# A two-layer graph network: target flags made once, tables laid out by partition, b_in added on VectorE, and new orders for the walks

## The diff under test

1. The flags of the targets (`pen`, `last`, `next`) are computed once at the start, for all 49 groups in 49 partitions, and written to DRAM. The forward part loads `f_pen` and `f_last` instead of `f_dst` and its own comparisons; the backward part loads `b_next` instead of `b_dst`.
2. The tables of indices (`idx_table`, `put_dram`, `row_dram`) are laid out with one contiguous run for each partition.
3. In the backward part the product of `ones_row` with `b_in_row` on TensorE goes, and VectorE adds `b_in` to the product in PSUM.
4. The lists of the backward walks have other orders and other lags, on all engines.

```diff
-    put_dram = nc.dram_tensor("put_dram", [EG * P, T], I32, kind="Internal").ap()
-    row_dram = nc.dram_tensor("row_dram", [EG * P, 2 * T], F32, kind="Internal").ap()
+    put_dram = nc.dram_tensor("put_dram", [P, EG * T], I32, kind="Internal").ap()
+    row_dram = nc.dram_tensor("row_dram", [P, EG * 2 * T], F32, kind="Internal").ap()
+    pen_dram, last_dram, next_dram = (nc.dram_tensor(n + "_dram", [1, EG * R], F32, kind="Internal").ap()
+                                      for n in ("pen", "last", "next"))
...
-                for i, index in enumerate((src_col, dst_col, next_col)):
-                    sp.dma_start(all_idx[:, i], index.rearrange("(g p) t -> p g t", p=P)).then_inc(idx_all, 16)
+                sp.dma_start(all_idx, idx_table.rearrange("p (i g t) -> p i g t", i=3, t=T)).then_inc(idx_all, 16)
+                sp.dma_start(all_dst, dst_table).then_inc(dst_all, 16)
...
-                    sp.dma_start(f_dst[:, k], dst_row[:, bass.ds(at_r, R + 2)].partition_broadcast(HEADS)).then_inc(f_loaded[k], 16)
...
+                def f_load_flags(a):
+                    s, at_r = a.slot(2), a.row(sp, R)
+                    if first_of(a):
+                        sp.wait_ge(flags_out, 48)
+                    held(sp, sp_passed, f_args_done, a.done(2))
+                    held(sp, sp_passed, f_rlast_done, a.done(2))
+                    sp.dma_start(f_pen[:, s], pen_dram[:, bass.ds(at_r, R)].partition_broadcast(HEADS)).then_inc(f_flagged[a.slot(U)], 16)
+                    sp.dma_start(f_last[:, s], last_dram[:, bass.ds(at_r, R)].partition_broadcast(HEADS)).then_inc(f_flagged[a.slot(U)], 16)
...
-                def f_flags(a):
-
-                    s, k = a.slot(2), a.slot(U)
-                    dve.wait_ge(f_loaded[k], a.landed(0, 5))
-                    after(dve, f_rlast_done, a.done(1))
-                    dve.tensor_tensor(f_same[:], f_dst[:, k, 1:R + 1], f_dst[:, k, 0:R], ALU.is_equal)
-                    dve.tensor_tensor(f_last[:], f_dst[:, k, 1:R + 1], f_dst[:, k, 2:R + 2], ALU.not_equal)\
-                       .then_inc(f_flags_done, 1)
...
-                    dve.wait_ge(f_flags_done, a.done())
-                    dve.tensor_scalar(f_pen[:], f_same[:], 1.0, FAR, ALU.subtract, ALU.mult).then_inc(f_pen_done, 1)
...
-                    dve.tensor_tensor(f_was[:, 0:1], f_max[:, s, 0:1], f_pen[:, 0:1], ALU.add)
                     dve.wait_ge(f_max_done, a.done())
-                    dve.tensor_tensor(f_was[:, 1:R], f_max[:, s, 1:R], f_pen[:, 1:R], ALU.add).then_inc(f_was_done, 1)
+                    dve.tensor_tensor(f_was[:], f_max[:, s, 0:R], f_pen[:, s], ALU.add).then_inc(f_was_done, 1)
...
-                act.dma_start(put_dram.rearrange("(g p) t -> p g t", p=P), all_put).then_inc(tables_out, 16)
-                act.dma_start(row_dram.rearrange("(g p) (a t) -> p g a t", p=P, a=2), all_rows).then_inc(tables_out, 16)
+                act.wait_ge(flags_all, 3)
+                for flag, dram in ((all_pen, pen_dram), (all_last, last_dram), (all_next, next_dram)):
+                    act.dma_start(dram.rearrange("a (g r) -> (a g) r", r=R), flag).then_inc(flags_out, 16)
+                act.dma_start(put_dram.rearrange("p (g t) -> p g t", t=T), all_put).then_inc(tables_out, 16)
+                act.dma_start(row_dram.rearrange("p (g a t) -> p g a t", a=2, t=T), all_rows).then_inc(tables_out, 16)
...
-                    sp.dma_start(b_dst[:, k], dst_row[:, bass.ds(at_r + 1, R + 1)].partition_broadcast(P)).then_inc(b_loaded[k], 16)
+                    sp.dma_start(b_next[:, k], next_dram[:, bass.ds(at_r, R)].partition_broadcast(P)).then_inc(b_loaded[k], 16)
...
-                    dve.tensor_tensor(b_next[:], b_dst[:, k, 0:R], b_dst[:, k, 1:R + 1], ALU.is_equal).then_inc(b_next_done, 1)
...
-                    dve.tensor_tensor(b_xij[:, s], bank[:, B_W, 0:T * FF].rearrange("p (j f) -> p j f", j=T), b_ww[:, s], ALU.mult)\
+                    after(dve, b_xij_done, a.done(1))
+                    dve.tensor_tensor(b_hb[:], bank[:, B_W, 0:T * FF].rearrange("p (j f) -> p j f", j=T), b_in_b, ALU.add)\
+                       .then_inc(b_hb_done, 1)
+                    dve.wait_ge(b_hb_done, a.done())
+                    dve.tensor_tensor(b_xij[:, s], b_hb[:], b_ww[:, s], ALU.mult)\
                        .then_inc(b_xij_done, 1)
...
-                    pe.matmul(bank[:, B_W, 0:T * FF], ones_row[:], b_in_row[:].rearrange("p j f -> p (j f)"), start=True, stop=False)
                     for j in range(T):
-                        last = pe.matmul(hh_of(j), b_u1T[:, j * P:(j + 1) * P], w_in_sb[:], start=False, stop=(j == T - 1))
+                        last = pe.matmul(hh_of(j), b_u1T[:, j * P:(j + 1) * P], w_in_sb[:], start=True, stop=True)
...
-                walk(sp, EG, [(EACH, 8, b_load_sources), (EACH, 0, b_load), (EACH, 14, b_spill_lead)], (1, T), ROUND, DEEP)
+                walk(sp, EG, [(EACH, 6, b_load_sources), (EACH, 0, b_load), (EACH, 8, b_spill_lead)], (1, T), ROUND, DEEP)
...
-                walk(pool, EG, [(EACH, 0, b_products), (EACH, 11, b_store(2)), (EACH, 11, b_store(3)), (SOLO, 11, b_add(2)),
-                                (SOLO, 11, b_add(3)), (EACH, 10, b_store(0)), (EACH, 10, b_store(1)), (SOLO, 10, b_add(0)),
-                                (SOLO, 10, b_add(1))], (1, 5, T), ROUND, DEEP)
+                walk(pool, EG, [(EACH, 6, b_store(0)), (EACH, 6, b_store(1)), (EACH, 0, b_products), (SOLO, 9, b_add(2)),
+                                (SOLO, 9, b_add(3)), (EACH, 6, b_store(2)), (EACH, 6, b_store(3)), (SOLO, 8, b_add(0)),
+                                (SOLO, 8, b_add(1))], (1, 5, T), ROUND, DEEP)
...
-                walk(dve, EG, [(EACH, 9, b_messages), (EACH, 0, b_back), (EACH, 7, b_shift_of_x1), (EACH, 2, b_gates),
-                               (EACH, 3, b_shift_of_w), (EACH, 10, b_base), (EACH, 5, b_residual), (EACH, 6, b_result),
-                               (EACH, 7, b_softplus), (EACH, 2, b_mixed), (SOLO, 9, b_sources_free), (EACH, 9, b_sources),
-                               (EACH, 1, b_dots), (EACH, 5, b_shift_of_y)], (1, T, 3, 5), ROUND, DEEP)
+                walk(dve, EG, [(EACH, 6, b_result), (EACH, 2, b_gates), (EACH, 3, b_shift_of_w), (EACH, 7, b_softplus),
+                               (EACH, 5, b_residual), (EACH, 0, b_back), (EACH, 5, b_shift_of_y), (SOLO, 7, b_sources_free),
+                               (EACH, 7, b_sources), (EACH, 8, b_messages), (EACH, 6, b_base), (EACH, 7, b_shift_of_x1),
+                               (EACH, 2, b_mixed), (EACH, 1, b_dots)], (1, T, 3, 5), ROUND, DEEP)
...
-                walk(act, EG, [(EACH, 4, b_transposed), (SOLO, 11, b_totals_free), (EACH, 11, b_totals), (EACH, 7, b_roots_of_x1),
-                               (EACH, 7, b_softplus), (EACH, 3, b_roots_of_w), (EACH, 2, b_exps), (EACH, 6, b_last_norm),
-                               (EACH, 0, b_hidden_rows), (EACH, 2, b_part_of_he), (EACH, 8, b_filters), (EACH, 7, b_x1_normed),
-                               (EACH, 8, b_x1_transposed), (EACH, 3, b_normed), (EACH, 4, b_hidden), (EACH, 5, b_roots_of_y)],
+                walk(act, EG, [(EACH, 0, b_hidden_rows), (EACH, 7, b_x1_normed), (EACH, 6, b_softplus), (EACH, 3, b_transposed),
+                               (EACH, 1, b_exps), (EACH, 2, b_roots_of_w), (EACH, 7, b_x1_transposed), (EACH, 6, b_roots_of_x1),
+                               (EACH, 7, b_filters), (EACH, 1, b_part_of_he), (EACH, 4, b_roots_of_y), (SOLO, 8, b_totals_free),
+                               (EACH, 8, b_totals), (EACH, 2, b_normed), (EACH, 4, b_last_norm), (EACH, 3, b_hidden)],
...
-                walk(pe, EG, [(EACH, 3, b_up), (EACH, 7, b_filters), (EACH, 7, b_x1_transposes), (EACH, 9, b_totals),
-                              (EACH, 5, b_filters_hidden), (EACH, 2, b_transposes), (EACH, 0, b_aggregates), (EACH, 7, b_products),
-                              (EACH, 3, b_down)], (1, 5), ROUND, DEEP)
+                walk(pe, EG, [(EACH, 4, b_down), (EACH, 7, b_x1_transposes), (EACH, 8, b_totals), (EACH, 3, b_up),
+                              (EACH, 7, b_products), (EACH, 0, b_aggregates), (EACH, 2, b_transposes), (EACH, 6, b_filters),
+                              (EACH, 5, b_filters_hidden)], (1, 5), ROUND, DEEP)
```

More of the change, by code:

```diff
@@ L293, in build @@
             "c_centred")
-        idx_all, put_all, tables_out = sems("idx_all", "put_all", "tables_out")
+        idx_all, put_all, tables_out, dst_all, flags_all, flags_out = sems(
+            "idx_all", "put_all", "tables_out", "dst_all", "flags_all", "flags_out")
         def row(v):
@@ L307, in build @@
                  (wk_sb[:], Wk), (wq_sb[:], Wq), (wv_sb[:], Wv), (wdis_sb[:], W_dis), (w_in_sb[:], w_in),
-                 *((b_in_row[:, j], b_in.rearrange("(a d) -> a d", a=1)) for j in range(T)), (wf1_sb[0:FW, :], w_f1),
+                 (b_in_row[:], row(b_in)), (wf1_sb[0:FW, :], w_f1),
```

(74 more changed lines are left out.)

37 lines of the change are left out of this document (13 added, 24 removed).

## The computation

```python
h = relu(layernorm(x))                                   # all nodes
# layer 0: attention over the edges of one target, then a gate, two norms and an MLP
logits = (k[src] * q[dst]).per_head_sum() / sqrt(d) + edge_weight[:, None] @ W_dis
att = segment_softmax(logits, dst)                       # max, exp, sum over equal dst
he = segment_sum(v * att, dst)
beta = sigmoid([he, h, he - h] @ W_beta)
he = beta * h + (1 - beta) * he
x = x + layernorm(relu(layernorm(he) @ W_ff1) @ W_ff2 + he)
# layer 1: continuous filter over the same edges
h = relu(layernorm(x))
Wij = (ssp(f_ij @ w_f1 + b_f1) @ w_f2 + b_f2) * edge_weight[:, None]
x_ij = (h @ w_in + b_in)[dst] * Wij
out = x + ssp(segment_sum(x_ij, src) @ w_o1 + b_o1) @ w_o2 + b_o2
```

## The kernel as it stood

| what | value |
|---|---|
| time, median of 3 runs | 3270.37 us (3265.67 to 3272.84) |
| profiled execution, own time | 3262.51 us |
| its span | 3260.8 us |
| PE busy | 2333.3 us (72%) |
| PEld busy | 1510.2 us (46%) |
| DVE busy | 2376.6 us (73%) |
| ACT busy | 2264.1 us (69%) |
| POOL busy | 2292.5 us (70%) |
| granted TensorE clock, mean of the span | 0.779 |
| DMA | 291.37 MB, 260212 packets, 143500 of them under 512 B |

### One profiled run, no edit

One profiled execution on the slowest core, in us unless ns is written; L12 is line 12 of the kernel. 1 busy time (PEld: TensorE's weight loads), 2 busy tenths in 40 slices (PEclk: granted clock), 3 DMA queues, 4 the chain that ended last, 5 costly groups with the idle time before them and its releaser, 6 DMA issues. The chain is left out here.

```text
span 3260.8 us, 46714 instructions
## 1 busy us (share of the span) xinstructions
PE 2333.3 (72%) x9908; PEld 1510.2 (46%) x9908; DVE 2376.6 (73%) x6591; ACT 2264.1 (69%) x5933; POOL 2292.5 (70%) x1538
## 2 busy tenths in 40 slices
PE   1788888888888888888883789989899243433432
PEld 0455554545445454454551577767677222222221
DVE  3899999999999999999996899999997111111111
ACT  1798988988889888888984998889888022222221
POOL 2677767767677676776761278878777778888886
PEclk9999988998989999899996777777777555555555
DMA  9653332333323333333323355555554222333322
GB/s 161 223 190 111 101 112 90 110 99 110 101 89 111 98 105 100 95 111 98 99 80 112 84 95 98 99 98 100 93 84 52 27 30 30 31 31 30 31 30 26
DMA packets 260212, 291.37 MB, mean 89 GB/s; under 512 B 143500, under 2 KB 170083, under 8 KB 259985
## 3 DMA queue, kind: packets, MB, share of 16 engines
q1 hardware_dynamic: 158528, 199.77, 20.5%
q0 software_dynamic: 81536, 62.77, 14.7%
q10 hardware_dynamic: 19920, 26.66, 2.7%
HBM read 154.35 MB, written 136.44 MB: 89 GB/s over the span
## 5 line engine op out<-in xcount | busy, mean ns | idle before, releaser
L478 POOL DMA_INDIRECT room<-in_x_dram,room x392 | 472.9, 1206 | 105.1 <-issue 94.8
L1034 PEld LDWEIGHTS bank<-w_c,room 128*128 128x128 f32 x3136 | 443.0, 225 | 202.2 <-issue 117.8
L1034 PE MATMUL bank<-w_c,room 128*128 128x128 f32 x3136 | 479.4, 316 | 67.4 <-ACT room L927 40.5
L593 POOL TENSOR_TENSOR room<-room 128x1024 f32<-128x1024 f32 x98 | 232.1, 2368 | 253.5 <-ACT room L945 252.5
L945 ACT ACTIVATE room<-room 128x128 f32<-128x128 f32 x784 | 328.8, 491 | 98.2 <-DVE room L812 98.1
L1206 POOL DMA_INDIRECT agg<-room x196 | 324.6, 1656 | 89.9 <-issue 63.6
L1021 PE MATMUL bank<-room,w_c 128*128 128x512 f32 x784 | 385.3, 614 | 0.0
L577 POOL TENSOR_TENSOR room<-room,wb_row 128x1024 f32<-128x1024 f32 x98 | 228.8, 2335 | 197.9 <-DVE room L730 196.9
L1206 POOL DMA_INDIRECT out_dram<-room x196 | 315.8, 1611 | 73.6 <-issue 56.4
L911 ACT ACTIVATE room<-room 128x128 f32<-128x128 f32 x784 | 319.1, 493 | 2.6 <-issue 2.6
L1594 ACT ACTIVATE room<-bank 64x512 f32<-64x512 f32 x49 | 29.0, 591 | 418.8 <-PE bank L1698 418.8
(11 more groups left out here) (210 smaller groups left out, 6347.5 us busy)
## 6 DMA issues: line engine op xcount, KB each, us to landing
room<-in_x_pairs_dram SPq DMA_DIRECT2D x98, 512.0 KB, 4.5
out_dram<-room SPq DMA_DIRECT2D x98, 512.0 KB, 3.0
agg<-zeros ACTq DMA_DIRECT2D x50, 512.0 KB
xd_dram<-room SPq DMA_DIRECT2D x49, 264.0 KB, 2.1
room<-xd_dram SPq DMA_DIRECT2D x49, 264.0 KB
room<-in_dst_row_dram SPq DMA_DIRECT2D x49, 256.5 KB
room<-in_attrT_dram SPq DMA_DIRECT2D x49, 256.0 KB
q_dram<-room SPq DMA_DIRECT2D x49, 256.0 KB, 4.8
```

What stands on the lines that cost most here:

```text
L478: pool.indirect_dma_start(to, None, dram, bass.IndirectOffsetOnAxis(ap=index, axis=0), bounds_check=last_row, oob_is_err=False).then_inc(s ...
L593: pool.tensor_tensor(d_out[:, k], d_out[:, k], d_xc[:, k].rearrange("p (j d) -> p j d", j=TD), ALU.add)\
L1034: last = pe.matmul(tiles(D_O)[:, j], d_rz[:, e * H2 + h, j * P:(j + 1) * P], w2_c[:, h], start=(h == 0), stop=(h == H2 - 1))
```

## On the chip

| | before | after |
|---|---|---|
| time, median | 3268.02 us (3264.92 to 3272.84, 4 runs) | 3189.01 us (3187.45 to 3190.93, 4 runs) |
| profiled execution, own time | 3262.51 us | 3187.79 us |
| its span | 3260.8 us | 3186.1 us |
| PE, DVE, ACT, POOL busy | 2333.3, 2376.6, 2264.1, 2292.5 us | 2311.3, 2330.0, 2271.8, 2286.1 us |
| granted clock, mean | 0.779 | 0.778 |

The account below looks back on a forecast made before the run. The prediction took VectorE to set the forward pace, with VectorE, TensorE and ScalarE close together backward. Gains of 22 (start), 65 (forward), 15 (backward) and 13 us (filling and draining) sum to 115 us, so 3155 us, range 3095 to 3220 us.

Parts of the forecast that it names:

- The start, forecast at 22 us: Program start: row_dram's store gets short with one run for each partition, and the first zeros go faster; 22 us off.
- The forward part, forecast at 65 us: Forward part: two comparisons and a penalty leave VectorE in each of 49 groups; 65 us off.
- three quarters of the 87 us: Forward part: of 87 us freed on VectorE, 65 us counted, since ScalarE comes close and TensorE has less slack.
- The pace of the backward part, forecast to give 15 us: Backward part: TensorE loses 64 us, VectorE about 15 us; 15 us counted, the pace being VectorE's and ScalarE's as well.
- 64 us by the mean length of two passes: Backward part: TensorE loses two passes of 648 ns in each group, 64 us over 49 groups.
- The ends, forecast at 13 us for filling and draining: Backward walks: lags go from 14 to 9 at most, which shortens filling and draining by some 13 us.
- The way to the other side that was named: Backward ticks each wait 2 us more (98 us), forward gain only 15 us: 3330 us; slower by over 0.2%, chance 0.05.

## Looking back

### Why the prediction was right in sum and wrong in its parts

The forecast was 3155 us, in a range of 3095 to 3220 us, and faster by over 0.2% with a chance of 0.92. Measured were 3189 us, 79 us less than before, where 115 us had been forecast. The main cause of the gain is the start of the program (27.7 us) and its forward part (about 40 us). The backward part gave some 7 us: `b_in` added on VectorE instead of TensorE and the new lists of the backward walks are each worth about 1% of the time alone, and together nothing. That the time fell inside the range is partly luck. The forward part and the backward pace were forecast 22 and 29 us too high, the start and the draining 6 and 8 us too low, and 20 us of the forward gain came from the turns of a loop, which were not in the sum.

- **The start, forecast at 22 us, gave 27.7 us.** The mechanism was right: ScalarE's scattered store of row_dram held its queue for 15.86 us and the zeros behind it for 11.70 us, and both fell to 0.45 and 3.53 us. With that layout alone put back, the second tick came 17.9 us later and the kernel took about 15 us more. Left out of the sum was the one load of the three indices, with which VectorE got to its tables 5.3 us sooner.

- **The forward part, forecast at 65 us, gave 42.8 us over the ticks, and not in the way forecast.** The step that failed took VectorE for the busiest engine and so counted three quarters of the 87 us that the flags had cost it. VectorE stayed the busiest, but the flags stood between a result and the instruction that needs ScalarE's roots of it. Of their 1.7 us in a pair of ticks 0.75 us turned into a wait there; that gap shrank by 1.0 us (2.55 to 1.58 us), 46 us in all. About half of this was lost again: 12 us to the copy of the maximum, which used to stand among the flags and now stands ahead of its scan with a wait behind it, and 8 us net to small instructions of VectorE that run beside GpSimd's long ones (one group of 128x8 products went from 308 to 660 ns). With two multiplications of 0.60 us put into that gap in each pair, 60 us of work in all, the kernel took only 7 us longer by its ratio to the kernel before; with the same two in the same place at the other tick it took 166 us longer. So work was nearly free in the one place and cost nearly three times its length in the other. The other 20 us are VectorE's idle time at the turn of the loop, about 5.0 us at each of 8 turns before and 2.5 us now. That they shortened the forward part is read from the trace; no run isolates them.

- **The pace of the backward part, forecast to give 15 us, cost 14 us over the 49 groups.** The step that failed is the count of 15 us for all that TensorE loses and VectorE gains. It took TensorE's loss as 64 us by the mean length of two passes that overlap; by the busy time of the same passes (25.4 us for 46 of them, before the change) it is 1.1 us a group, 54 us. Above all, what the move of b_in is worth depends on the lists. With the old lists it took a group from 15.49 to 14.44 us, and the kernel without the new lists took 3148 us, 37 us less than the whole change by the ratios. With the new lists it went the other way, from 15.11 us with b_in on TensorE to 15.88 us on VectorE. With b_in on VectorE the new lists thus cost 1.44 us a group. Of that, 0.77 us is VectorE's own instructions, stretched, above all a sum of two SBUF tiles (1495 ns on the mean, 1002 ns with the old lists), which starts earlier within a product of GpSimd. The rest is time in which VectorE stands idle, partly for ScalarE's roots of y (14.1 us in 450 us).

- **The ends, forecast at 13 us for filling and draining, gave 20.7 us at the drain and cost 2.7 us at the fill.** No row stood behind the 13 us. With the old lists and lags the stretch from the last scan to the last addition is 158.1 us, as before, and with the new ones 137.7 us. Lists and lags were changed together in these runs, so it is argued and not shown that the lags alone did it.

- **The way to the other side that was named (shorter lags, every backward tick 2 us longer)** is the direction that the backward pace took with b_in on VectorE, by 1.44 us a group. With b_in on TensorE the new lists made a group 0.38 us shorter.

The exact chain that holds the new lists at 15.88 us stays open, and so does the part of TensorE's granted clock, 0.77 from 1850 to 2300 us with b_in on VectorE and 0.82 with b_in on TensorE. A guess that the chain was TensorE's filters behind VectorE's messages was tried by moving the messages ahead of the sources: that wait went, and the group rose to 17.52 us over another loop of the three engines.

### What to carry to other kernels

Before work is taken off the busiest engine, look at what runs on the others during it: if the next instruction needs a result that another engine starts on when this work starts, only the part beyond that latency is gained. Time a change of lists and a change of load apart from each other as well as together, since each moves the engine that sets the pace. A small instruction with two SBUF inputs on VectorE is worth keeping out of GpSimd's long ones when another engine waits for it: here one of 0.17 us took 2.30 us. Read a wait from all its occurrences: one tick showed 1.31 us here, and the mean of 40 was 0.75 us.

### What the runs showed of the hardware that was not expected

**The turn of a loop has a price that changes with the code.** Ahead of the first instruction of a round VectorE stood idle for 5.0 us at each of the 8 turns before and for 2.5 us after, with nothing to wait for that the profile shows. These are the groups of that instruction from 200 to 1500 us, before:

```profile
L722 DVE BATCH_NORM_STATS2 room<-room 128x6 f32<-128x256 f32 x308 | 107.8, 413 | 34.9 <-issue 34.9
```

and after:

```profile
L733 DVE BATCH_NORM_STATS2 room<-room 128x6 f32<-128x256 f32 x316 | 110.6, 412 | 20.1 <-issue 20.1
```

By the Trainium skill, "Runtime: NRT & Kernel Launch", section "Instruction fetch mechanics", a taken branch to a page that is not in the engine's window forces a fetch of it before execution goes on. No run here isolates that as the cause, so it stays a reading.

**TensorE's clock changed level within each backward group.** In the changed kernel, from 2298 to 2303 us, just behind TensorE's wait of 2.5 us, the granted clock was 0.50 (1.2 GHz), and from 2304 to 2308 us it was 1.00 (2.4 GHz), with TensorE busy throughout both:

```profile
core 0: us, PE busy (x) PEld busy (x) DVE busy (x) ACT busy (x) POOL busy (x), PEclk, DMA share, GB/s
2298.00:2303.00 5.00, 5.00 (x18) 3.52 (x17) 4.93 (x6) 3.77 (x10) 4.21 (x5) 0.50 0.86 171
2304.00:2308.00 4.00, 4.00 (x26) 3.04 (x26) 3.81 (x11) 3.94 (x16) 3.39 (x3) 1.00 0.44 72
```

TensorE's 16 products at L1663 took 3.29 to 3.78 us in every group from 2000 to 2300 us there; with b_in on TensorE they took 2.05 us in four groups of that stretch.
